# A feature-major copy of x2 made by transposing DMAs instead of TensorE transposes

## What was changed

The transposes of x2 on TensorE and their evictions on ScalarE are taken out. SyncE issues one transposing DMA per tile, from `x2d` in DRAM to `Xln2_fm`, when the tile's store has landed; in the order of its queue it stands behind the next tile's store, spill and load. Two semaphores, for even and odd tiles, count them. TensorE waits for the first 14 tiles ahead of the first piece of the shared expert, and for the last two ahead of their logits, which now stand behind piece 3 (before: the logits of the last tile behind piece 2, the other fifteen behind piece 1).

```diff
-        for what, tt in (("m", t - 1), ("x", t - 2), ("q", t), ("k", t), ("T", t + 1)):
+        for what, tt in (("m", t - 1), ("q", t), ("k", t), ("T", t + 1)):
...
+            def turn_x2(t):
+                sp.wait_ge(s_x2d, 16 * (t + 1))
+                if t == 0:
+                    sp.wait_ge(s_vev, NPT)
+                sp.dma_start_transpose(out=Xln2_fm[:, :, t * 128:(t + 1) * 128],
+                                       in_=x2d_t[:, t, :]).then_inc(s_xt[t % 2], 16)
+
             for t in range(NT):
                 b = (NPT + t) % XR
                 sp.wait_ge(s_x2, t + 1)
...
                     sp.dma_start(out=xtile[:, b, :], in_=x_own_t[:, t + XR, :]).then_inc(s_x[b], 16)
+                if t > 0:
+                    turn_x2(t - 1)
+            turn_x2(NT - 1)
...
-                if t > 1:
-                    pe.wait_ge(s_x2, t - 1)
-                    to_tbank("x", t - 2, x2_bf)
                 if t > 0:
                     pe.wait_ge(s_tbe, tuse["m", t - 1])
...
-            pe.wait_ge(s_x2, NT - 1)
-            to_tbank("x", NT - 2, x2_bf)
...
-            pe.wait_ge(s_tbe, tuse["x", NT - 2])
+            for k in range(2):
+                pe.wait_ge(s_xt[k], 16 * (NT // 2 - 1))
             shared_up(0)
             pe.wait_ge(s_ap, 2 * NT)
             shared_up(1)
             pe.wait_ge(s_gw, 16)
-            for t in range(NT - 1):
+            for t in range(NT - 2):
                 logits(t)
-            pe.wait_ge(s_x2, NT)
-            to_tbank("x", NT - 1, x2_bf)
             shared_up(2)
-            pe.wait_ge(s_tbe, tuse["x", NT - 1])
+            shared_up(3)
+            for k in range(2):
+                pe.wait_ge(s_xt[k], 16 * (NT // 2))
+            logits(NT - 2)
             logits(NT - 1).then_inc(s_gl, 1)
-            for c in range(3, 10):
+            for c in range(4, 10):
                 shared_up(c)
...
-                if t > 1:
-                    from_tbank("x", t - 2, Xln2_fm[:, :, (t - 2) * 128:(t - 1) * 128])
...
                     if t > 1:
-                        act.wait_ge(s_tb, tuse["x", t - 2])
                         act.wait_ge(s_x2d, 16 * (t - 1))
...
-            from_tbank("x", NT - 1, Xln2_fm[:, :, (NT - 1) * 128:NT * 128])
             shared_silu(2)
```

More of the change, by code:

```diff
@@ L264, in build_nc @@
     for t in range(NT + 1):
-        for what, tt in (("m", t - 1), ("x", t - 2), ("q", t), ("k", t), ("T", t + 1)):
+        for what, tt in (("m", t - 1), ("q", t), ("k", t), ("T", t + 1)):
             if 0 <= tt < NT:
                 tuse[what, tt] = len(tuse) + 1
-    tuse["x", NT - 1] = len(tuse) + 1
     with ExitStack() as ctx:
@@ L299, in build_nc @@
         s_su1, s_su3, s_sus, s_suev = sem("su_h1"), sem("su_h3"), sem("su_silu"), sem("su_ready")
+        s_xt = tuple(sem(f"x2_turned{i}") for i in range(2))
         s_cho, s_rank, s_inv = sem("chosen_ready"), sem("rank_mm"), sem("invert_mm")
```

## The program it belongs to

```python
x = x + _layernorm(attn(_layernorm(x)))          # 16 heads, decay per head, gate g, width 1024
xf = _layernorm(x).reshape(-1, 1024)             # called x2 below
scores = softmax(xf @ gate_w.T) + gate_b         # 16 experts in 4 groups; 2 groups, then 2 experts kept
y = sum over the 2 chosen experts of weight * (silu(xf @ We1 + be1) * (xf @ We3 + be3) @ We2 + be2)
z = silu(xf @ ws1 + bs1) * (xf @ ws3 + bs3) @ ws2 + bs2     # shared expert, for every token
x = x + _layernorm(y + z)
```

## Where the time went without the edit

| | |
|---|---|
| time, median of 3 runs | 1458.89 us |
| profiled execution: its own time, its span | 1457.93 us, 1456.4 us |
| busy share: PE, DVE, ACT, POOL | 86%, 59%, 28%, 23% |
| PE busy in 460 to 580 us (own stage) | 111.65 of 120 us |
| PE busy in 827 to 876 us (end of the own stage, start of the shared expert) | 33.86 of 49 us |
| PE busy in 876 to 980 us (shared expert, routing) | 96.74 of 104 us |
| DMA queue q0 (GpSimd's), share of the 16 engines' span | 53.3% |
| chain that ended last, shares | PE 59%, DMA 17%, DVE 10% |

### Profiler output for the unedited kernel

How to read it: one execution, slowest core, us unless ns; L and a number is a source line. 1 busy time by engine, 2 the same in 40 slices (tenths; PEclk the granted TensorE clock), 3 DMA queues, 4 the chain that set the end, 5 groups by cost and what they waited for, 6 DMA issues and landing times.

```text
span 1456.4 us, 23220 instructions; the slowest of 8 cores (1423.9 to 1456.4 us)
## 1 busy us (share of the span) xinstructions
PE 1258.4 (86%) x7907; PEld 631.0 (43%) x7907; DVE 852.1 (59%) x1348; ACT 409.9 (28%) x468; POOL 328.3 (23%) x537
## 2 busy tenths in 40 slices
PE   0669999999998999999999688998978897998873
PEld 0335555555554545454544343444434443444221
DVE  0548888888887887788787636522212212222697
ACT  0212222222222334344434231122222322232122
POOL 0201111111110222212221400103334434342232
PEclk9989999999999999999999888999899989999997
DMA  9988988989764287567755891258577459563896
GB/s 185 205 195 109 154 149 144 160 145 157 144 131 58 67 121 115 114 131 115 120 99 103 120 176 31 91 205 301 174 242 263 145 182 335 168 215 110 276 326 263
DMA packets 56097, 238.28 MB, mean 164 GB/s; under 512 B 13791, under 2 KB 22367, under 8 KB 50736
## 3 DMA queue, kind: packets, MB, share of 16 engines
q0 software_dynamic: 29552, 153.19, 53.3%
q1 hardware_dynamic: 24128, 75.22, 15.6%
q10 hardware_dynamic: 2304, 8.39, 1.4%
HBM read 360.56 MB, written 96.47 MB: 314 GB/s over the span
## 4 chain that ended last, share of the span: by engine, by line
PE 59%; DMA 17%; DVE 10%; issue 5%; SPq 5%; POOL 2%; ACT 1%; DVEq 0%; POOLq 0%; ACTq 0%
PE pS L516 15%; DMA wring<-wxbf,widx 9%; PE pA L516 7%; PE pB L516 7%; PE pS L733 4%; PE pT L511 3%; DMA ws<-wshr 3%; DMA xtile<-x_pre 3%; PE pS L679 3%; PE pO L516 2%; DMA yb<-ysc 2%; PE pKT L516 2%; PE pA L733 2%; PE pB L733 2%; PE pO L754 2%
## 5 line engine op out<-in xcount | busy, mean ns | idle before, releaser
L390 POOL TENSOR_SCALAR ve<-mv 128x1 f32<-128x1 f32 x112 | 36.2, 323 | 727.4 <-DVE mv L920 727.2
L516 PE MATMUL pS<-wvT,xlnfm 128*128 128x512 bf16 x848 | 194.0, 382 | 0.0
L516 PEld LDWEIGHTS pS<-wvT,xlnfm 128*128 128x128 bf16 x848 | 81.4, 99 | 89.3 <-issue 3.0
L516 PE MATMUL pA<-wkT,xlnfm 128*128 128x512 bf16 x424 | 101.7, 383 | 1.4 <-ACT xlnfm L799 1.4
L516 PE MATMUL pB<-wkT,xlnfm 128*128 128x512 bf16 x424 | 100.2, 379 | 0.0
L733 PE MATMUL pS<-wring,XgT 128*128 128x512 bf16 x384 | 97.4, 399 | 0.0
L488 POOL DMA_INDIRECT ysc<-Yb,ydst x48 | 48.3, 1006 | 201.7 <-DVE Yb L1201 190.8
L917 DVE BATCH_NORM_STATS2 bnb<-xtile 128x6 f32<-128x512 f32 x80 | 55.1, 689 | 56.9 <-DMA vdec_sb<-vdec 39.4
L792 ACT ACTIVATE xln_bf<-xtile,nmr,rstd 128x1024 bf16<-128x1024 f32 x64 | 78.8, 1233 | 12.0 <-POOL nmr L395 12.0
L1208 DVE TENSOR_TENSOR htm<-pB,h 128x512 bf16<-128x512 f32 x24 | 16.6, 692 | 109.3 <-PE pB L733 109.3
L459 POOL DMA_INDIRECT wring<-wxbf,widx x48 | 48.7, 1014 | 127.0 <-DVE tokx L1193 75.7
(11 more groups left out here) (328 smaller groups left out, 2429.4 us busy)
## 6 DMA issues: line engine op xcount, KB each, us to landing
wxbf<-wexp POOLq DMA_DIRECT2D x16, 3072.0 KB, 31.2
xtile<-x_pre SPq DMA_DIRECT2D x48, 512.0 KB, 15.0
xtile<-x_own SPq DMA_DIRECT2D x16, 512.0 KB, 4.0
xscr<-xtile SPq DMA_DIRECT2D x16, 512.0 KB, 14.2
uring<-xscr SPq DMA_DIRECT2D x16, 512.0 KB, 22.6
ya<-ysc SPq DMA_DIRECT2D x16, 512.0 KB, 22.0
yb<-ysc SPq DMA_DIRECT2D x16, 512.0 KB, 23.1
out<-obuf ACTq DMA_DIRECT2D x16, 512.0 KB, 8.3
```

What stands on the lines that cost most here:

```text
L516: last = pe.matmul(bank, xf[:, ch * 128:(ch + 1) * 128], wT[wname][:, ch, hf * 512:(hf + 1) * 512], start=(ch == 0), stop=(ch == 7))
```

## On the chip

The kernel now needs 4.1% more time.

The changed kernel is slower: its ratio to the kernel before is 1.0409, with a 95% interval of 1.0354 to 1.0465, 0.0409 x 1457.72 = some 60 us by the median of before, now of 6 runs. The profiled execution took 1522.42 us, its span is 1520.9 us (before 1457.93 and 1456.4). The median of all six runs, 1572.87 us, also holds runs in which one die ran at a lower clock; the ratios leave such runs out, and so does the single time of the plain reads further down (their other run took 1529.44 us).

What follows compares the result with a forecast made beforehand. TensorE was taken to bound the kernel in the own-tile attention stage. Terms: -6 stage, +8 tile 13, +9 store, +14 read, less 4 from transposing to logits, giving +21 us: 1480 us, range 1450 to 1512.

Steps and rivals of the forecast that it cites:

- The stage of the core's own tiles: Attention stage over the core's own tiles: removing fourteen tiles' transposes of x2, 0.45 us each, gains about 6.3 us.
- The read of tile 13: Before the first shared matmul: tile 13's transpose, issued only after tile 14's store, delays it; part of about 8 us.
- The 8 us: Behind the last tile: cost of tile 13's late transpose plus two shared evictions ScalarE runs before writing tile 15's x2.
- Whatever delays the last logits: Behind the last tile: a serial chain of 32.5 us from the logits, so any delay there delays the kernel one for one.
- the price of the read: Transposing read while shared weights load: 9 to 26 us, bounded by a plain store and one weight transfer; +14 in the sum.
- The store of tile 15: Behind the last tile: x2 must be stored before being read back; a plain 256 KB store took 9.2 us, counted +9.
- the 4 us of before: Behind the last tile: time the kernel before spent from transposing tile 15's x2 to its logits, subtracted from the sum.
- The rival: Behind the last tile: reads land within a few us beside weight loads, only the 6 us gain remains, 1453 us; no own chance.

## Afterwards

### Why the prediction was wrong

The forecast was 1480 us, range 1450 to 1512, that is +21 us; measured was +4.1%, about 60 us. The direction and the place were right; the size that decided, the time of the transposing read beside the weight load, was not.

The main cause of the measured slowdown: the transposing reads of the last two tiles run beside the load of the shared expert's weight ws2, one transfer of whole rows in packets of about 16 KB, and the two bring each other almost to a stop. The reads, 4 to 7 us each in quiet, took up to 74.3 us, ws2 84.5 us instead of 27.8 us; TensorE waited 73.75 us for them on the slowest core, with the routing behind it, and 59.1 us of the slowdown lie in that stretch as a mean of the cores. With ws2 held back until the reads had landed, the kernel took 1.0075 times the time of before, not 1.0409; with the reads held back until ws2 had landed, both reads took 5.1 us together. Plain reads of the same bytes in pieces of the same size at the same place needed 23.8 us, and with ws2 loaded in four parts of 256 columns at its old time the transposing reads landed in 13.9 us. So it takes both the transposing read and the weight load in whole rows.

Point by point:

- The stage of the core's own tiles was to gain 14 x 0.45 = 6.3 us, since TensorE was said to work there without idle time. It had some (342.66 of 370 us busy on the slowest core; most of the rest were waits for VectorE's masked scores), but those waits didn't take up the gain. In a quiet tile the gain nearly came: on the slowest core the tile's period, read from one transpose of m to the next, was 23.91 and 24.26 us in turn before and 23.47 and 23.87 us after. But the stage as a mean of the cores fell only from 395.3 to 393.9 us, and to 391.0 us in the kernel that keeps the reads for the first 14 tiles alone. Four tiles on that core took about 25 us or more, where two did before. In the longest, 27.48 us, ScalarE waited 5.97 us for x2's store beside the cast of an expert's weights (a 3 MB transfer of GpSimd's queue from DRAM to DRAM), TensorE stood for 2.19 us, and the next 16 matmuls took 5.05 instead of 3.62 us at a granted clock of 0.82 to 0.84. What brought more of them was not tested.
- The read of tile 13 is issued only behind tile 14's store, and the first shared matmul waits for it: so it was. The stretch from the last m to the first shared piece grew from 8.4 to 12.7 us, 4.3 us where 8 were taken. The 8 us also counted two shared evictions that ScalarE runs before it writes x2 of tile 15; they ran there before as well, and the write came 18.9 us behind the start of the last m's transpose (18.8 before), so they added nothing.
- Whatever delays the last logits was to delay the kernel one for one: so it was. From the last logits to the routing's choice the cores took 29.2 us before and 29.6 us after, and from there to the end 556.4 us in both.
- The step that failed is the price of the read: "No row prices the transposing read; I bound it by the store from below and by one weight transfer from above, 9 to 26 us". It took a median of 65.0 us in that stretch. The store of tile 15, the read and the 4 us of before were to make +19 us together; the stretch that holds them grew from 17.0 to 76.1 us, by 59.1. The bound amounts to taking it that transfers side by side share the engines' time. The traces show that they lost it: 41 GB/s in all where the weight load had run at 136 GB/s before. Rows of other transfers bounded this one on neither side: in quiet it took 4.0 us and more, under the 9, and beside ws2 up to 74.3 us, over the 26; only tile 13's read, beside the parts of ws1 and ws3 (the shared expert's other weights), lay between them with 14.9 us. The row of ws2 itself, 27.8 us, would have given nearly the same upper bound.
- The rival, that the reads land within a few us even beside the weight loads and the kernel takes 1453 us, holds only without ws2 beside them: with ws2 held back the two reads landed in a median of 8.0 us beside the last parts of ws1 and ws3. With ws2 beside them in small pieces they took 13.9 us, and that kernel was still slower than before (ratio 1.0115). Even with the last two tiles back on TensorE nothing was gained (ratio 1.001): the own stage's gain went into the wait for tile 13's read, with 15.4 us to the first shared piece instead of 8.4.

The sum by the means of the cores is -1.4 + 4.3 + 59.1 + 0.4 = 62.4 us, which is the difference of the two profiled executions up to the routing's choice to within rounding (62.3).

The Trainium skill, page "DMA: Bandwidth & Descriptors", section "Latency and other measured facts", gives 261 GB/s for a transposing DMA with a non-contiguous middle dimension, measured on one kernel, which would make about 1.0 us of 256 KB (an estimate from that figure); in quiet the traces show 4.0 us and more, from issue to landing. The section "Rules for kernel authors" of the same page says that "A transpose next to ordinary DMAs needs nothing"; it stands there beside rules on what has to be put in order; taken as a statement on time it doesn't hold here: 5.1 us for two reads in quiet, up to 74.3 us for one beside ws2.

### What to carry to other kernels

A transposing DMA that is cheap where it was tried can be a dozen times dearer where it counts: look at what the other queues move at the moment when somebody waits for it, and price it there. Taking work off a full engine pays only if the last piece of it doesn't come to lie on a serial chain; here 13 tiles had slack and three did not. When two transfers slow each other beyond their shares, put one behind the other, or cut the large one into other pieces, before giving up either. Here that took away most of the loss (ratios 1.0075 and 1.0115 instead of 1.0409), but no order of the transfers brought the kernel below the time of before.

### What the runs showed of the hardware

Beside the load of ws2 in packets of about 16 KB, a transposing read's packet held a DMA engine for 0.57 us, against 0.021 us with the queues otherwise empty, and the weight queue's packets (those of ws2 and the last 0.5 KB ones of ws1 and ws3) for 0.74 us in the mean, against 0.24 us for about the same mix beside plain reads in pieces of the same size. With ws2 in packets of 0.5 KB the two queues moved 168 GB/s together, against 41 GB/s. Why the size or the form of the load decides was not tested further.

Beside an expert cast, which moves in packets of 0.52 MB / 16 = 32 KB, the reads were slow in another manner, so large packets in the other queue alone don't account for the collapse of both: two of the own stage's reads took 29.8 and 33.5 us, the second about as long as the cast beside it, and the cast kept its time (28.3 us; the median of before is 31.2). TensorE waits for neither of the two.

While TensorE stood, the granted clock was 0.51 over the 60 us from 865 to 925 us (the lower of its two levels, 1.2 GHz, almost all the time), and the first shared piece behind the wait took 5.55 us instead of 3.62.
